# Pair table, edge records and basis tables between the fourth and the fifth graph layer: placed in other phases

## The diff under test

The sums per tile and the pair table move from a block of their own into the vector work of the fourth layer, behind its second group of tiles. What is left of `order_edges` and `edge_fields` becomes one block. In it the seven gathers of records have a buffer and a semaphore each, and none waits for another; the loads of bases (SyncE's queue) and of coefficients (ScalarE's queue, before GpSimd's) start in this block too, and their splits stand among the fields of the records. `relation_table` begins with its tiles.

```diff
--- in dense(), fourth layer only (kind == "mean")
+            ends_ps = sem("ends_ps")
+                totals_ps = psum[:, GT + 1, :]
...
                     @block.tensor
                     def _(pe):
...
+                        if kind == "mean":
+                            nc.tensor.matmul(totals_ps[:, 0:NT], ones[:, :], deg_d[:, :], start=True, stop=True)
+                            nc.tensor.matmul(totals_ps[:, NT:NT + 1], ones[:, :], moved[:, :], start=True, stop=True).then_inc(ends_ps, 1)
                         for g in range(NG + 1):
...
                     @block.vector
                         for g in range(NG):
                             evacuate(g)
                             finish(g)
+                            if kind == "mean" and g == 1:
+                                dve.wait_ge(ends_ps, 1)
+                                o(nc.vector.tensor_copy(moved_i[:, :], totals_ps[:, NT:NT + 1]))
+                                o(nc.vector.tensor_copy(tot_d[:, :], totals_ps[:, 0:NT]))
+                                o(nc.vector.tensor_tensor_scan(ends_d[:, :], tot_d[:, :], zeros_t[:, :], 0.0, ALU.add, ALU.add))
+                                o(nc.vector.tensor_tensor(starts_d[:, :], ends_d[:, :], tot_d[:, :], ALU.subtract))
+                                pair_table(o)
--- order_edges() and edge_fields() become one function with one block; the same lines leave order_edges()
-        def order_edges():
+        def edge_fields(tables):
+            raw = sb("bases_raw", [P, 2, BASES * D], F32, tables)
...
+            rows = sb("rows", [P, 2, BASES * D], F32, tables)
...
+                rows_buf = space[:, 0:PAIR_COLS * 512].rearrange("p (u n) -> p u n", n=512)
+                rows_in = [sem(f"rows_in{u}") for u in range(PAIR_COLS)]
                     @block.gpsimd
                     def _(pool):
-                        pool.wait_ge(ends_known, 1)
+                        nc.gpsimd.memset(comp[:, 0, :], 0.0).then_inc(comp_zero, 1)
                         n_moved = pool.value_load(moved_i[0:1, 0:1], min_val=0, max_val=EDGES)
                         with pool.If(n_moved > 0):
                             place_by_tile(pool)
                         for u in range(PAIR_COLS):
-                            if u >= 2:
-                                pool.wait_ge(tp, u - 1)
-                            pool.indirect_dma_start(rows_buf[:, u % 2, :], None,
+                            pool.indirect_dma_start(rows_buf[:, u, :], None,
                                                     rec_d.rearrange("(r j) f -> r (j f)", j=P),
-                                                    bass.IndirectOffsetOnAxis(row_i[:, u:u + 1], 0)).then_inc(rows_in[u % 2], 16)
+                                                    bass.IndirectOffsetOnAxis(row_i[:, u:u + 1], 0)).then_inc(rows_in[u], 16)
+                    @block.sync
+                    def _(sp):
+                        for k in range(2):
+                            sp.dma_start(raw[:, k, :].rearrange("p (b o) -> p b o", o=D),
+                                         L3_gnn_bases[:, k * P:(k + 1) * P, :].rearrange("b i o -> i b o")).then_inc(bases_in, 16)
+                    @block.scalar
+                    def _(act):
+                        act.wait_ge(comp_zero, 1)
+                        with nc.allow_non_contiguous_dma(reason="tables of 1 KB, once"):
+                            for n in range(16):
+                                act.dma_start(comp[n * BASES:(n + 1) * BASES, 0, n % 4 * RELS:(n % 4 + 1) * RELS],
+                                              L3_gnn_w_comp.rearrange("r b -> b r")).then_inc(comp_in, 16)
+                        for k in range(2):
+                            act.wait_ge(bases_masked, k + 1)
+                            nc.scalar.copy(b_hi[:, k, :], rows[:, k, :]).then_inc(bases_split, 1)
...
                     @block.vector
                     def _(dve):
...
+                        def split_base(k):
+                            dve.wait_ge(bases_in, 32)
+                            nc.vector.tensor_scalar(rows[:, k, :].bitcast(I32), raw[:, k, :].bitcast(I32), MASK, None, ALU.bitwise_and)\
+                                .then_inc(bases_masked, 1)
+                            dve.wait_ge(bases_masked, k + 1)
+                            nc.vector.tensor_tensor(b_lo[:, k, :], raw[:, k, :], rows[:, k, :], ALU.subtract).then_inc(bases_split, 1)
+                        def split_coefficients():
+                            dve.wait_ge(comp_in, 16 * 16)
+                            nc.vector.tensor_scalar(comp[:, 1, :].bitcast(I32), comp[:, 0, :].bitcast(I32), MASK, None, ALU.bitwise_and)\
+                                .then_inc(comp_split, 1)
+                            dve.wait_ge(comp_split, 1)
+                            nc.vector.tensor_copy(c_hi[:, :], comp[:, 1, :]).then_inc(comp_split, 1)
+                            nc.vector.tensor_tensor(c_lo[:, :], comp[:, 0, :], comp[:, 1, :], ALU.subtract).then_inc(comp_split, 1)
...
                         for u in range(PAIR_COLS):
...
                             nc.vector.tensor_copy(weight[:, here], field(3)).then_inc(cp, 1)
+                            if u == 4:
+                                split_base(0)
+                            if u == 5:
+                                split_base(1)
+                        split_coefficients()
                         dve.wait_ge(cp, PAIR_COLS)
+                        dve.wait_ge(bases_split, 4)
+                        dve.wait_ge(comp_split, 3)
...
+            return raw, b_hi, b_lo, c_hi, c_lo, rows
--- relation_table()
-                @block.gpsimd
-                def _(pool):
-                    nc.gpsimd.memset(comp[:, 0, :], 0.0).then_inc(comp_zero, 1)
...
-                            pool.dma_start(comp[n * BASES:(n + 1) * BASES, 0, n % 4 * RELS:(n % 4 + 1) * RELS],
-                                           L3_gnn_w_comp.rearrange("r b -> b r")).then_inc(comp_in, 16)
...
-                        sp.dma_start(raw[:, k, :].rearrange("p (b o) -> p b o", o=D),
...
-                    pe.wait_ge(bases_split, 4)
-                    pe.wait_ge(comp_split, 2)
...
-                        nc.scalar.copy(b_hi[:, k, :], rows[:, k, :]).then_inc(bases_split, 1)
...
-                    dve.wait_ge(comp_in, 16 * 16)
...
-                    for k in range(2):
-                        dve.wait_ge(bases_in, 32)
...
--- build()
-        order_edges()
-        edge_fields()
         tables = ExitStack()
         with tables:
-            relation_table(tables)
+            relation_table(tables, *edge_fields(tables))
```

More of the change, by code:

```diff
@@ L1421, in sums_to_state @@
             dve.wait_ge(counted, NT)
-        def order_edges():
+        def edge_fields(tables):
+            raw = sb("bases_raw", [P, 2, BASES * D], F32, tables)
+            b_hi, b_lo = sb("b_hi", [P, 2, BASES * D], F32R, tables), sb("b_lo", [P, 2, BASES * D], F32R, tables)
+            comp = sb("comp", [P, 2, P], F32, tables)
+            c_hi, c_lo = sb("c_hi", [P, P], F32R, tables), sb("c_lo", [P, P], F32R, tables)
+            rows = sb("rows", [P, 2, BASES * D], F32, tables)
             own = ExitStack()
@@ L1447, in order_edges @@
                 sem = nc.alloc_semaphore
-                order, flag_mm, ends_known, general_sem, rounds_in, ring_sem, edges_in, passed_pool = (
-                    sem(n) for n in ("order2", "flag_mm", "ends_known", "general", "rounds_in", "ring_filled", "edges_in", "passed_pool"))
+                general_sem, rounds_in, ring_sem, edges_in, passed_pool = (
+                    sem(n) for n in ("general", "rounds_in", "ring_filled", "edges_in", "passed_pool"))
                 placed = [sem("placed0"), sem("placed1")]
@@ L1518, in place_by_tile @@
                         pool.wait_ge(placed[h], 16 * half_l * (EW // LANES))
+                rows_buf = space[:, 0:PAIR_COLS * 512].rearrange("p (u n) -> p u n", n=512)
+                tile_wide = sb("tile_wide", [P, PAIR_COLS, P], F32, own)
+                fields = sb("fields", [P, 2, 2 * P], F32, own)
+                place_low, place_mid = sb("place_low", [P, npf], I32, own), sb("place_mid", [P, npf], I32, own)
+                order, wide, tp, cp = (sem(n) for n in ("order3", "wide", "fields_transposed", "fields_copied"))
+                rows_in = [sem(f"rows_in{u}") for u in range(PAIR_COLS)]
+                bases_in, comp_in, comp_zero, comp_split, bases_masked, bases_split = (
+                    sem(n) for n in ("bases_in", "comp_in", "comp_zero", "comp_split", "bases_masked", "bases_split"))
                 with nc.Block() as block:
@@ L1569, in _ @@
                         for u in range(PAIR_COLS):
-                            pe.wait_ge(rows_in[u % 2], 16 * (u // 2 + 1))
+                            pe.wait_ge(rows_in[u], 16)
                             if u >= 2:
                                 pe.wait_ge(cp, u - 1)
```

(33 more changed lines are left out.)

## The program it belongs to

```python
def edges():                                   # sorted by dst
    src = randint(100000 values, 0..6249); dst = floor(6250 * uniform ** 2)
    edge_type_32 = randint(0..31); edge_weight1 = uniform                # one of each per edge

x = layernorm(x + two_layers_of_mean_aggregation(x))                     # W0, W1, silu
x = layernorm(x + graph_convolution(x))                                  # L1_gnn_W
x = layernorm(x + top32_features_then_mean_over_neighbours(x))           # L2_gnn_W_self, L2_gnn_W_neigh

def _L3_gnn_ref(h, src, dst, rel_type, norm, bases, w_comp):
    weight = jnp.einsum('rb,bio->rio', w_comp, bases)      # 32 relations from 8 bases, 256x256 each
    xw = jnp.einsum('ni,rio->nro', h, weight)              # 6250 x 32 x 256
    msg = xw[src, rel_type] * norm
    out = jax.ops.segment_sum(msg, dst, num_segments=h.shape[0])
    return jax.nn.relu(out)

x = layernorm(x + _L3_gnn_ref(x, src, dst, edge_type_32, edge_weight1, L3_gnn_bases, L3_gnn_w_comp))
```

## Baseline

| what | value |
| --- | --- |
| time, median of 3 runs | 5503.99 us (5503.42 to 5506.63) |
| the profiled execution's own time | 5485.41 us |
| its span | 5483.6 us |
| busy: PE, DVE, ACT, POOL | 3985.6, 2205.7, 2489.6, 1633.1 us |
| granted TensorE clock, mean | 0.885 of full speed |
| DMA | 933.69 MB, mean 170 GB/s |

### One profiled run, no edit

How to read it: one execution, slowest core, us unless ns; L and a number is a source line. 1 busy time by engine, 2 the same in 40 slices (tenths; PEclk the granted TensorE clock), 3 DMA queues, 4 the chain that set the end, 5 groups by cost and what they waited for, 6 DMA issues and landing times. The chain is left out here.

```text
span 5483.6 us, 61236 instructions
## 1 busy us (share of the span) xinstructions
PE 3985.6 (73%) x17200; PEld 2940.3 (54%) x17200; DVE 2205.7 (40%) x5193; ACT 2489.6 (45%) x5161; POOL 1633.1 (30%) x1722
## 2 busy tenths in 40 slices
PE   0118877788799996999988999577777556555553
PEld 0106655566588874777766888444444344334432
DVE  8840111111333333433344211366565544444446
ACT  0024544456566664555546666255555422222221
POOL 1077777773000000000000000100000177777773
PEclk9999998899899998999999999788888777777786
DMA  9522332333655548999966455299999833333333
GB/s 393 240 79 81 112 95 74 100 96 94 190 149 150 153 136 208 225 222 226 226 170 177 143 145 141 74 320 326 324 325 319 279 104 103 104 102 102 104 103 98
DMA packets 849912, 933.69 MB, mean 170 GB/s; under 512 B 395130, under 2 KB 788514, under 8 KB 817907
## 3 DMA queue, kind: packets, MB, share of 16 engines
q1 hardware_dynamic: 691100, 708.67, 43.4%
q0 software_dynamic: 68640, 118.18, 7.9%
q10 hardware_dynamic: 89907, 103.65, 5.9%
HBM read 404.56 MB, written 395.56 MB: 146 GB/s over the span
## 5 line engine op out<-in xcount | busy, mean ns | idle before, releaser
L1855 POOL DMA_INDIRECT work<-rel_table,idx_rel x832 | 804.0, 966 | 1080.3 <-PEq L1861 827.2
L1869 PE MATMUL psum<-work,onehot 128*128 128x256 f32 x1664 | 608.6, 530 | 462.0 <-DMA work<-rel_table,idx_rel 299.9
L190 POOL DMA_INDIRECT count_t<-count_col,at_t x783 | 764.4, 976 | 247.1 <-issue 247.1
L1869 PEld LDWEIGHTS psum<-work,onehot 128*128 128x128 f32 x1664 | 418.5, 263 | 652.4 <-DVE work L1894 543.3
L1199 PE MATMUL psum<-hl_gcn,values_gcn 128*128 128x512 f32 x2450 | 638.5, 410 | 73.3 <-ACT values_gcn L1113 57.3
L787 PE MATMUL psum<-hl_first,values_first 128*128 128x512 f32 x2450 | 681.7, 401 | 0.0
L1845 ACT ACTIVATE onehot<-onehot,weight 128x128 f32<-128x128 f32 x832 | 265.5, 389 | 796.0 <-DVE onehot L1882 796.0
L1199 PE MATMUL psum<-hl_sage,values_sage 128*128 128x512 f32 x2450 | 587.3, 397 | 36.4 <-ACT values_sage L1113 22.9
L1199 PE MATMUL psum<-hl_mean,values_mean 128*128 128x512 f32 x2450 | 560.9, 391 | 24.3 <-ACT values_mean L1113 22.9
L1894 DVE TENSOR_TENSOR work<-work,psum 128x256 f32 x832 | 350.7, 422 | 562.1 <-PE psum L1869 461.1
L1199 PEld LDWEIGHTS psum<-hl_gcn,values_gcn 128*128 128x128 f32 x2450 | 454.1, 191 | 212.3 <-ACT values_gcn L1113 73.6
(11 more groups left out here) (296 smaller groups left out, 4710.1 us busy)
## 6 DMA issues: line engine op xcount, KB each, us to landing
rel_table<-bases_raw SPq DMA_DIRECT2D x131, 1024.0 KB, 6.4
count_t<-state SPq DMA_DIRECT2D x50, 1568.0 KB, 28.1
chunk_sage<-count_t SPq DMA_DIRECT2D x225, 320.0 KB, 3.2
count_c<-chunk_gcn ACTq DMA_DIRECT2D x225, 320.0 KB, 3.5
chunk_mean<-count_c SPq DMA_DIRECT2D x225, 320.0 KB, 3.0
state<-count_t SPq DMA_DIRECT2D x275, 256.0 KB, 3.2
rel_table<-stage SPq DMA_DIRECT2D x65, 1024.0 KB
rows<-by_base SPq DMA_DIRECT2D x392, 128.0 KB
```

The costliest lines, as they stand in the source:

```text
L190: pool.indirect_dma_start(count_t_flat, bass.IndirectOffsetOnAxis(at_t[:, col:col + 1], 0), count_col[:, col:col + 1], None).then_inc(scat ...
L1855: pool.indirect_dma_start(gathered[:, q % RING * GROUP + k, :], None, rows_dram, bass.IndirectOffsetOnAxis(idx_rel[:, pair:pair + 1], 0))\
L1869: ins = nc.tensor.matmul(products[:, slot, :], onehot[:, slot, :], gathered[:, g * GROUP + k, :], start=True, stop=True)
```

## Measured

About level: a run takes 0.45% less time than it did.

| | before | after |
| --- | --- | --- |
| time, median | 5504.73 us (5495.94 to 5506.63, 6 runs) | 5481.81 us (5470.17 to 5483.28, 6 runs) |
| ratio of the times | | 0.9955, 95% interval 0.9943 to 0.9966 |
| the profiled execution's own time, its span | 5485.41 us, 5483.6 us | 5481.69 us, 5479.7 us |
| end of the fourth layer to the first product with the bases | 66.68 us | 38.95 us |
| from there to the last gather of the last layer | 1869.2 us | 1882.9 us |

The account below looks back on a forecast made before the run. The prediction took one serial chain, not any engine's throughput, to bound the kernel around the change. Flag 1.5, records 3.5, fields and permutation 16.1, splits 9.1 and block change 1.5 summed to 31.7 against 64.1 us: 5472 us, between 5464 and 5482.

Parts of the forecast that it names:

- one serial chain: From the first copy of the sums to the first product with the bases: 64.1 us in which every engine mostly waits.
- takes the pair table for nothing: Fourth layer: the pair table fits into an idle 38.95 us of VectorE, so it costs nothing.
- start where the sums stood: Start of the new block behind the fourth layer: claimed to come about where the sums stood before.
- read the flag for moved edges: New block, before the first gather: reading the moved flag, an estimated 1.5 us.
- then 3.5 us to the first records: New block, after the first gather: 3.5 us to the first records, as before the change.
- The rest of the chain: After the first records: 16.1 us of fields and permutation, 9.1 of splits, 1.5 for block change and first transposes.
- The loads land while VectorE is at the fields: New block: loads of bases and coefficients, needing about 17 us before, land while VectorE is at the fields.
- The way to a slower kernel: Coefficient loads on ScalarE's queue taking four times 16.8 us: first product near 3552, end about 5513 us; slower had chance 0.02.
- the sum's 32.4: Whole stretch to the first product with the bases: 31.7 us against 64.1, stated as 32 us less.

## Looking back

### Why the prediction had the direction right and the gain too large

The prediction was 5472 us, 32 us less; measured were 5481.81 us, 22.9 us less between the medians. That is 0.2 us inside the upper end of the stated range (5464 to 5482), and the six runs lie between 5470.17 and 5483.28, so which side of that end the median fell on was luck.

The main cause of the gain is that three things left one serial chain between the fourth layer and the first product with the bases: the pair table, the wait for the coefficients, and the gathers' waits for a buffer. It went from 66.7 to 39.0 us, 27.7 less. Six further kernels, which leave out the transposition of the third layer's edge counts, take it apart. With that alone the stretch of the changed kernel stays as it is (39.3 us) and that of the kernel before is 65.9, 26.6 more. With one part of the change undone at a time, the early loads are worth 9.8 us of the stretch, the pair table in the fourth layer 6.3 us, and the gathers' own buffers 5.6 us. That leaves 4.9 of the 26.6. Some 3.5 of these are one delay counted twice: the first records need 8.6 us with the whole change, 5.1 with the pair table put back and 3.4 with the loads put back, so each of these two runs gets time back that the kernel before (3.4 us) gets back only once. The other 1.4 were not taken apart.

Point by point:

- That the stretch is one serial chain was right, though VectorE doesn't mostly wait in it, as was said: it was busy for 33.0 of the 64.1 us.
- That an idle time of VectorE in the fourth layer takes the pair table for nothing was right: 38.95 us of idle time became 28.27, and the layer takes 570.0 us where it took 569.8.
- The new block was to start where the sums stood, 2.55 us behind the fourth layer's end, and to read the flag for moved edges in an estimated 1.5 us; that puts the first gather of edge records 4.05 us behind that end. It was 4.5 (3490.14 less 3485.62).
- **The step that failed: "then 3.5 us to the first records"**, from the issue of the first gather until its records reach TensorE. They took 8.1 us. The 3.5 us were read where the DMA engines had next to nothing else to do (at most 5 GB/s from 3,476 us to that gather). In the new block the 2 MB of bases are issued 3 us ahead of the first gather and the coefficients beside them, and all three share the same 16 engines, nine tenths busy or more for about 12 us. With the loads of bases and coefficients moved back behind the records these took 3.4 us; with only the bases held back, 4.7 us; with both loads early, in the same set of kernels, 8.6. So of the extra 5.2 us, 3.9 go with the bases and 1.3 with the coefficients, if the two delays add up; the bases alone were not run.
- The rest of the chain was right: the fields of the records and the permutation of indices, the splits, and the block's change were put at 26.7 us (16.1, 9.1 and 1.5) and took 26.3 (3498.24 to 3524.57).
- The loads land while VectorE is at the fields, as was said: the splits show no wait. Their price is the delay of the records above, so that moving the loads was worth 9.8 us and not the whole wait of 16.8 that VectorE had for the coefficients before.
- The way to a slower kernel, coefficient loads that take four times as long, did not come about. Their issue was slowed all the same: ScalarE's queue needed 18.4 us to issue the 16 of them, and 10.4 us with the bases held back.

Of the 9.5 us between the sum's 32.4 (a chain of 64.1 us before, counted from the first copy of the sums per tile, less 31.7 after) and the measured 22.9, the failed step is 4.6; with 0.5 for the flag and 0.4 the other way the stretch came out 4.7 us longer than forecast. The other 4.8 us, between the 27.7 us of the stretch and the 22.9 of the medians, lie within the measurement's interval of 19 to 31 us. The blocks behind the stretch can have given back 2.8 of them at most, going by one profile each: from the first product to the last gather the changed kernel took 1,882.9 us, with the counts transposed or not, and the kernel before, with the counts not transposed, 1,880.1. The 1,869.2 us of the profile before belong to an execution shorter than all its timed runs. What makes one execution shorter than another by 10 us and more was not tried, and stays open. The kernels with untransposed counts bear the stretch out: there the kernel before took 25.0 us longer than the changed one.

The Trainium skill says in "DMA: Bandwidth & Descriptors", section "Queues, rings and completion order", that each DMA engine takes turns between the queues it has work for, one packet at a time. The traces agree as far as they reach: records issued on one queue, 3 us behind 2 MB on another, neither wait for all of it (the slower of the two loads of bases lands 12.9 us after its issue, near 3,500 us, and the records are at TensorE by 3498.24) nor pass it by, but take 8.1 us where without these loads they take 3.5.

### What to carry to other kernels

A time to landing holds for the queues' load at which it was read: before transfers are moved to start together, add up their bytes and ask which of them the next engine waits for first. Here 3.97 MB at about 320 GB/s are 12 us of full DMA engines, and a small transfer, the first 128 records of 2 KB, was the one that the chain waited for. Holding the big load, the bases, back until all records had landed was no cure, since its split came soon after: the stretch grew by 3.6 us.

And when the profile before is an execution shorter than every timed run, compare stretches, not spans: here the spans show 3.9 us, where the medians show 22.9 and the stretch 27.7.

### What the runs showed of the hardware that was not expected

- 4096 pieces of four bytes, 16 KB in all, delayed the first records of 2 KB by about 1.3 us where they ran beside them and the bases did not (4.7 us against 3.4), and by 1.7 in another kernel, where the bases had landed before (5.1).
- Issuing a load on ScalarE's queue took longer while the bases were in flight: the longest issue of the 16 coefficient loads was 3.49 us in the changed kernel, where the median was 0.60 us, and 3.32 us with the pair table put back, at a time when no gather was out yet; with the bases held back the longest was 1.28 us, though the gathers ran.
- Between its first instruction in the new block and its first gather GpSimd spent 2.83 us, more than half of the 4.5 us from the fourth layer's end to that gather. In them it reads the flag for moved edges from SBUF (0.51 us) and skips the code that the flag guards; no other wait shows. What the rest goes to, no run shows.
